# Alignment kernel: distances sent straight to their lanes in 32 DMAs, VectorE's preparation moved into its first waits

## The edit

The DRAM buffer, `receive` and the split into two parts of rows are gone. `send` now issues, for each column block and each direction of a batch, one DMA from 64 partitions of `dist` to one partition of `Dall`: 32 in all, 16 by SyncE (batches 0 and 2), 8 by GpSimd (batch 1), 8 by ScalarE (batch 3). The scan waits, at step 2q, for block q of all batches. VectorE's preparation, which stood between the last distances and the scan, is split into four functions placed between its first operations; GpSimd's clearing of `gather` and `place_row` is written as 32-bit words and comes earlier; `identh`, which nothing read, is dropped.

```diff
--- before.py
+++ after.py
@@ -116,7 +116,6 @@
         ident = sb("ident", [P, P])
         minus = sb("minus", [P, P])
         identb = sb("identb", [P, P], BF16)
-        identh = sb("identh", [P, P], F16)
         ones = sb("ones", [P, P])
         onesh = sb("onesh", [P, 1], F16)
         neghalf = sb("neghalf", [P, B])
@@ -148,7 +147,6 @@
         csq = sb("csq", [P, B])
         dist = sb("dist", [P, B, S])
         Dall = sb("Dall", [P, T, W + 1])
-        lane_rows = nc.dram_tensor("lane_rows", [QB, 2 * B, HS, W], F32, kind="Internal").ap()
 
         RN, MN = (T + 1) * (W + 1), T * (W + 1)
         arena = sb("arena", [P, RN + MN])
@@ -220,7 +218,7 @@
         lane_c, consts, dall_init = sem("lane_c"), sem("consts"), sem("dall_init")
         x_in = [sem(f"x_in{b}") for b in range(B)]
         c_in = [sem(f"c_in{b}") for b in range(B)]
-        sent, dall, minus_r, xnT2_r = sem("sent"), [[sem(f"dall{q}{c}") for c in range(2)] for q in range(QB)], sem("minus_r"), sem("xnT2_r")
+        dall, minus_r, xnT2_r = [[sem(f"dall{q}{c}") for c in range(2)] for q in range(QB)], sem("minus_r"), sem("xnT2_r")
         w_in, gates_in, small_in, late_in = sem("w_in"), sem("gates_in"), sem("small_in"), sem("late_in")
         room_r, bbh_r, std_r, sq1_r, psum0_r, wsum0_r, ws0_r, ws3_r, spread_r = (sem(n) for n in (
             "room_r", "bbh_r", "std_r", "sq1_r", "psum0_r", "wsum0_r", "ws0_r", "ws3_r", "spread_r"))
@@ -298,20 +296,14 @@
         AIDED = NE - 2
         expert = [E if s == SHARED else s - (s > SHARED) for s in range(NE)]
 
-        def send(eng, b):
+        def send(eng, b, blocks):
 
             eng.wait_ge(dst_r, 2 * b + 2)
-            eng.dma_start(lane_rows[:, 2 * b:2 * b + 2, :, :].rearrange("q s r w -> (s r) q w"),
-                          dist[:, b, :].rearrange("p (q w) -> p q w", w=W)).then_inc(sent, 16)
-
-        def receive(eng, q, c):
-
-            eng.wait_ge(sent, 16 * B)
-            eng.wait_ge(dall_init, 2)
-            a, z = PARTED[c], PARTED[c + 1]
-            eng.dma_start(Dall[q::SIDE, LAG * q + a:LAG * q + z, 1:W + 1], lane_rows[q, :, a:z, :]).then_inc(dall[q][c], 16)
-
-        PARTED = (0, 16, HS)
+            for q in blocks:
+                for s in range(2):
+                    lane = QUAD * b + SIDE * s + q
+                    eng.dma_start(Dall[lane:lane + 1, LAG * q:LAG * q + HS, 1:W + 1],
+                                  dist[HS * s:HS * s + HS, b, W * q:W * q + W]).then_inc(dall[q][0 if eng is nc.gpsimd else 1], 16)
 
         @block.sync
         def _(sync):
@@ -322,11 +314,11 @@
             sync.dma_start(w1f[:, :, E, :], sW1.rearrange("(k p) h -> p k h", p=P)).then_inc(w1_in, 16)
             for k in range(KT):
                 sync.dma_start(w1f[:, k, 0:E, :], rW1[:, P * k:P * k + P, :].rearrange("e p h -> p e h")).then_inc(w1_in, 16)
-            for b in range(B - 1):
-                send(sync, b)
-            for c in range(2):
-                receive(sync, 0, c)
-                receive(sync, 2, c)
+            sync.wait_ge(dall_init, 2)
+            send(sync, 0, (0, 1))
+            send(sync, 2, (0, 1))
+            send(sync, 0, (2, 3))
+            send(sync, 2, (2, 3))
 
             sync.dma_start(b1row[0:E, :], rb1).then_inc(small_in, 16)
             sync.dma_start(b1row[E:NE, :], sb1.rearrange("(a h) -> a h", a=1)).then_inc(small_in, 16)
@@ -349,7 +341,7 @@
             sync.wait_ge(o_out, 16 * B)
         READY = 7
         SELECT = 7
-        LANE = 14
+        LANE = 13
         B_LOADS = 9
 
         @block.gpsimd
@@ -365,7 +357,7 @@
             nc.gpsimd.tensor_scalar(minus[:, :], ident[:, :], -float(DM), None, ALU.mult).then_inc(minus_r, 1)
             nc.gpsimd.iota(steps[:, :, :], pattern=[[int(STEP), GROUP * S]], base=0, channel_multiplier=0,
                            allow_small_or_imprecise_dtypes=True).then_inc(consts, 1)
-            nc.gpsimd.memset(gather[:, 0, :, :], 0.0).then_inc(room_r, 1)
+            nc.gpsimd.memset(gather[:, :, :, :].rearrange("p k q l -> p (k q l)").bitcast(F32), 0.0).then_inc(room_r, 1)
 
             def root_of(b):
 
@@ -383,15 +375,13 @@
 
             root_of(0)
             token_norms(0)
+            nc.gpsimd.memset(place_row[:, :, :].rearrange("p r m -> p (r m)").bitcast(F32), 0.0).then_inc(room_r, 1)
             root_of(1)
             token_norms(1)
             root_of(2)
             root_of(3)
             token_norms(2)
             token_norms(3)
-            nc.gpsimd.memset(gather[:, 1, :, :], 0.0).then_inc(room_r, 1)
-            nc.gpsimd.memset(place_row[:, :, :], 0.0).then_inc(room_r, 1)
-
             nc.gpsimd.tensor_scalar(xsq[:, :], mv[:, :, 1], float(DM), None, ALU.mult).then_inc(xsq_r, 1)
 
             nc.gpsimd.memset(avg[:, :], -0.5 / DM).then_inc(avg_r, 1)
@@ -400,9 +390,8 @@
                            allow_small_or_imprecise_dtypes=True).then_inc(consts, 1)
             pool.wait_ge(rs, B)
             nc.gpsimd.tensor_tensor(std[:, :], var2[:, :], rstd[:, :], ALU.mult).then_inc(std_r, 1)
-            for c in range(2):
-                receive(pool, 1, c)
-                receive(pool, 3, c)
+            pool.wait_ge(dall_init, 2)
+            send(pool, 1, range(QB))
 
             count = [0]
 
@@ -568,7 +557,8 @@
                     evacuate_x(2)
             for b in range(B):
                 roots(b)
-            send(act, B - 1)
+            act.wait_ge(dall_init, 2)
+            send(act, B - 1, range(QB))
 
             def gate_tanh():
                 act.wait_ge(gates_in, 16 * 2)
@@ -1108,9 +1098,61 @@
                 dve.wait_ge(xnT_ps, b + 1)
                 nc.vector.tensor_copy(xnT[:, b, :], pXT[b % 2]).then_inc(xnT_r, 1)
 
+            def lane_parts():
+                dve.wait_ge(consts, 4)
+                nc.vector.tensor_scalar(pint[:, 0:1], pidx[:, :], SIDE - 1, None, ALU.bitwise_and).then_inc(lanes, 1)
+                nc.vector.tensor_scalar(pint[:, 1:2], pidx[:, :], SIDE, None, ALU.bitwise_and).then_inc(lanes, 1)
+                nc.vector.tensor_scalar(pint[:, 2:3], pidx[:, :], LANES - 2, None, ALU.bitwise_and).then_inc(lanes, 1)
+                nc.vector.tensor_copy(pf[:, :], pidx[:, :]).then_inc(lanes, 1)
+                nc.vector.tensor_copy(identb[:, :], ident[:, :]).then_inc(lanes, 1)
+                dve.wait_ge(lanes, 3)
+                nc.vector.tensor_copy(plane[:, 0:3], pint[:, 0:3]).then_inc(lanes, 1)
+                dve.wait_ge(lanes, 6)
+                nc.vector.tensor_scalar(corner[:, :], plane[:, 0:1], 0.0, BIG, ALU.not_equal, ALU.mult).then_inc(lanes, 1)
+                nc.vector.tensor_scalar(sgn[:, :], plane[:, 1:2], STEP / SIDE, -0.5 * STEP, ALU.mult, ALU.add).then_inc(lanes, 1)
+                nc.vector.tensor_scalar(off[:, :], plane[:, 1:2], -STEP * S / SIDE, STEP * (S - 0.5), ALU.mult, ALU.add).then_inc(lanes, 1)
+
+            def first_rows():
+                nc.vector.tensor_scalar(lower[:, 0:1], pf[:, :], float(HS), -2.0, ALU.is_ge, ALU.mult).then_inc(lanes, 1)
+                nc.vector.memset(R[:, 0, :], BIG).then_inc(ready0, 1)
+                nc.vector.memset(M[:, 0:LAG, 0:1], BIG).then_inc(ready0, 1)
+                nc.vector.memset(endB[:, 0:1], BIG).then_inc(ready0, 1)
+                nc.vector.memset(wpart[:, 1, :], 0.0).then_inc(ready0, 1)
+                nc.vector.memset(down_diag[:, :, 0:1], 0.0).then_inc(ready0, 1)
+                nc.vector.memset(onesh[:, :], 1.0).then_inc(ready0, 1)
+                dve.wait_ge(lanes, 10)
+                nc.vector.tensor_scalar(lower[:, 1:2], lower[:, 0:1], -STEP * (S - 1.0) / 2, None, ALU.mult).then_inc(lanes, 1)
+                nc.vector.tensor_scalar(lower[:, 0:1], lower[:, 0:1], 1.0, None, ALU.add).then_inc(lanes, 1)
+                dve.wait_ge(ready0, READY - 1)
+                nc.vector.tensor_copy(R[:, 0, 0:1], corner[:, :]).then_inc(lanes, 1)
+
+            def gathers():
+                dve.wait_ge(room_r, 2)
+                heads = ident[:, :].rearrange("p (l u) -> p l u", u=SIDE)
+                for kind, value in enumerate((1.0, LEFT)):
+                    nc.vector.tensor_scalar(gather[:, kind, :, P - LANES:P], heads[:, :, 0:QB].rearrange("p l q -> p q l"), value, None,
+                                            ALU.mult).then_inc(sel_r, 1)
+
+            def placings():
+                nc.vector.tensor_reduce(owner[:, :, :], ident[:, :].rearrange("p (g b s) -> p s g b", b=B, s=2), AX.X, ALU.add).then_inc(sel_r, 1)
+                nc.vector.tensor_scalar(neg[:, :], ident[:, :], -1.0, None, ALU.mult).then_inc(sel_r, 1)
+                nc.vector.memset(cf[:, :, :], 1.0).then_inc(ready0, 1)
+                dve.wait_ge(sel_r, 3)
+                home = place_row[:, 0, 0:1]
+                nc.vector.tensor_copy(bass.AP(home.tensor, home.offset, [list(home.ap[0]), [P + 1, GROUP], [GROUP, 2 * NG]]),
```

(71 more changed lines are left out.)

## The computation

```python
x = x + tanh(g_xattn) * align(ctx, layernorm(x))      # per batch, 128 x 256
x = x + tanh(g_ffn) * moe(layernorm(x))               # 8 experts, top 2, and a shared one

def align(small, large):                              # dynamic time warping
    D = sqrt(max(|a|^2 + |b|^2 - 2 a b, 0))           # 128 x 128
    R[i, j] = D[i, j] + min(R[i-1, j], R[i, j-1], R[i-1, j-1])
    path = backtrack(R)                               # argmin of the three, from the far corner
    return sum of small[i] over the path's (i, j), scattered to row j
```

## Where the time went without the edit

| what | value |
|---|---|
| time, median of 3 runs | 106.79 us (105.9 to 106.89) |
| the profiled execution: span | 104.0 us (cores 102.9 to 104.0) |
| VectorE busy | 89.6 us, 86% |
| TensorE busy | 79.0 us, 76% |
| ScalarE busy | 64.3 us, 62% |
| GpSimd busy | 44.0 us, 42% |
| chain that ended last | VectorE 56%, ScalarE 12%, TensorE 11%, DMA 10% |

### Its profile

How to read it: one execution, slowest core, us unless ns; L and a number is a source line. 1 busy time by engine, 2 the same in 40 slices (tenths; PEclk the granted TensorE clock), 3 DMA queues, 4 the chain that set the end, 5 groups by cost and what they waited for, 6 DMA issues and landing times.

```text
span 104.0 us, 2202 instructions; the slowest of 8 cores (102.9 to 104.0 us)
## 1 busy us (share of the span) xinstructions
PE 79.0 (76%) x581; PEld 57.5 (55%) x581; DVE 89.6 (86%) x558; ACT 64.3 (62%) x126; POOL 44.0 (42%) x90
## 2 busy tenths in 40 slices
PE   3989872339999635796866498768999999999930
PEld 3977862229866423255345396545554666558620
DVE  5569791999999999999999988879689999999880
ACT  0926839699135777329999900025579799999500
POOL 7758909840000006830124089300406488546830
PEclk9999996555899997558999999999999999999996
DMA  2969531879000000000000000000000000000023
GB/s 81 212 175 319 119 53 31 82 155 292 19 3 0 0 3 6 3 0 0 0 0 3 3 12 1 0 0 0 0 6 0 0 0 3 0 0 0 6 81 121
DMA packets 9280, 4.66 MB, mean 45 GB/s; under 512 B 4154, under 2 KB 9220, under 8 KB 9268
## 3 DMA queue, kind: packets, MB, share of 16 engines
q1 hardware_dynamic: 7716, 3.53, 14.8%
q10 hardware_dynamic: 1392, 0.85, 2.7%
q0 software_dynamic: 160, 0.14, 0.8%
HBM read 3.70 MB, written 0.79 MB: 43 GB/s over the span
## 4 chain that ended last, share of the span: by engine, by line
DVE 56%; ACT 12%; PE 11%; DMA 10%; issue 5%; POOL 1%; DVEq 1%; SPq 1%; POOLq 0%
DVE arena L1202 10%; DVE arena L1215 9%; DVE arena L1212 6%; DMA xt<-x 5%; DVE junk L1284 5%; DVE DF L1184 5%; ACT arena L733 4%; DVE LF L1189 4%; ACT Dall L740 4%; ACT turned L743 3%; DMA Dall<-lane_rows 3%; DVE arena L1352 2%; PE bank L1009 2%; DMA lane_rows<-dist 2%; PE bank L1068 1%
## 5 line engine op out<-in xcount | busy, mean ns | idle before, releaser
L1212 DVE TENSOR_TENSOR_SCAN arena<-arena,Dall 128x33 f32<-128x33 f32 x70 | 15.5, 221 | 2.2 <-DMA Dall<-lane_rows 2.2
L901 PE MATMUL bank<-DF,gather 128*128 128x128 f16 x64 | 11.0, 237 | 6.6 <-DVE LF L1189 6.6
L774 PE MATMUL bank<-ident,ones 128*128 128x128 f32 x66 | 11.6, 318 | 3.5 <-POOL ones L363 1.8
L1202 DVE TENSOR_TENSOR arena<-arena 128x32 f32<-128x32 f32 x70 | 13.9, 199 | 0.0
L1068 PE MATMUL bank<-w,Dall 128*128 128x256 f16 x108 | 13.1, 273 | 0.2 <-POOL Dall L415 0.2
L1418 DVE SCALAR_TENSOR_TENSOR xt<-bank,gout,xt 128x256 f32<-128x256 f32 x30 | 12.4, 477 | 0.7 <-PE bank L1068 0.7
L415 POOL TENSOR_TENSOR Dall<-turned,Dall 128x512 f16<-128x512 f32 x9 | 10.5, 1165 | 5.6 <-ACT turned L743 4.0
L1009 PE MATMUL bank<-xT,w 128*128 128x512 f16 x54 | 12.5, 380 | 0.3 <-ACT xT L538 0.3
L901 PEld LDWEIGHTS bank<-DF,gather 128*128 128x128 f16 x64 | 6.8, 107 | 10.7 <-DVE DF L1184 8.6
L774 PEld LDWEIGHTS bank<-ident,ones 128*128 128x128 f32 x66 | 10.3, 225 | 4.0 <-POOL ones L363 1.8
L1068 PEld LDWEIGHTS bank<-w,Dall 128*128 128x128 f16 x108 | 10.0, 98 | 3.3 <-POOL Dall L415 0.9
(11 more groups left out here) (270 smaller groups left out, 208.9 us busy)
## 6 DMA issues: line engine op xcount, KB each, us to landing
w1f<-L_ffn_rW SPq DMA_DIRECT2D x2, 512.0 KB, 7.0
w2f<-L_ffn_rW SPq DMA_DIRECT2D x1, 1024.0 KB, 6.8
xt<-x SPq DMA_DIRECT2D x4, 128.0 KB, 4.4
ct<-ctx ACTq DMA_DIRECT2D x4, 128.0 KB, 4.6
out<-xt SPq DMA_DIRECT2D x2, 128.0 KB, 2.3
out<-xt ACTq DMA_DIRECT2D x2, 128.0 KB, 2.4
lane_rows<-dist SPq DMA_DIRECT2D x3, 64.0 KB, 1.8
w1f<-L_ffn_sW SPq DMA_DIRECT2D x1, 128.0 KB, 5.4
```

What stands on the lines that cost most here:

```text
L774: nc.tensor.matmul(o, ones[:, :], ident[:, :], start=True, stop=True)
L901: mm = nc.tensor.matmul(pFlags[:, :, W * q:W * q + W], gather[:, kind, q, lanes_of], flags[:, rows, :], start=(n == 2 and kind == 0), stop ...
L1202: nc.vector.tensor_tensor(M[:, t, 1:W + 1], R[:, t, 1:W + 1], R[:, t, 0:W], ALU.min).then_inc(mrow, 1)
L1212: nc.vector.tensor_tensor_scan(R[:, t + 1, :], M[:, t, :], Dall[:, t, :], BIG, ALU.min, ALU.add).then_inc(costs, 1)
```

## Forecast, written ahead of the run

Two DMA trips in a row were taken to bind the kernel between the last square root and the scan; step 6 coming 1.65 us earlier, nearly all reaching the end, gave 106.8 - 1.5 = 105.3 us, range 104.1 to 107.3.

## On the chip

Run time went up by 2.5%.

The changed kernel takes 108.61 us (median of 4 runs, 108.49 to 109.31) against 106.48 us for the kernel before (4 runs, 105.9 to 106.89). It became slower. The ratio, taken from the fast runs alone, in which no die runs at a lower clock than the other, is 1.025 (95% interval 1.0209 to 1.0291); the medians of all runs give 1.020.

What follows compares the result with a forecast made beforehand.

Steps and rivals of the forecast that it cites:

- Two DMA trips in a row bind the start of the scan: Before scan step 0: store issued at 13.35 lands 1.84 us later, only then loads issue; scan starts at 18.09.
- Issuing decides when the seventh step can run: Scan step 6 needs block 3: SyncE's last of 16 DMAs issued at 17.6, at 0.45 us each; step at 19.6, not 21.26.
- A short DMA lands like the old store, in 1.84 us: Landing time of the new DMAs on SyncE: 1.84 us, so its last, issued at 17.6, lands at 19.5.
- The scan can start 2.4 us earlier, at 15.6: Scan step 0: block 0 needs one trip, issue at 13.35, second issue 0.39 later, 1.84 to land: about 15.6.
- GpSimd's eight start their last at 16.8 and land at 19.4: GpSimd's queue: eight DMAs from near 11.7 at 0.73 us each, last starts at 16.8, landing estimated at 2.6 us.
- From there on the gain or loss reaches the end: After scan step 6: VectorE's scan sets the pace until 54.6, so nearly all of the 1.65 us gain reaches the end.
- The strongest way to the other side: SyncE's queue: 0.69 us per issue, last issued at 21.4, step 6 2 us later, kernel 108.8 us; slower given 0.17.

## Afterwards

### Why the prediction was wrong

The main cause of the 2.5%: SyncE issues 16 of the 32 DMAs one after another, one every 0.66 us, so the last leaves at 21.0 us on the slowest core (median of the cores 21.5). It lands at about 24.5 there (median 23.6), and the seventh step of VectorE's scan, the first that needs all column blocks, waits for it. By the medians that step starts at 23.78, against 21.13 before. Cut into twice as many DMAs with the same bytes, the kernel took 118.21 us (one run), 9.6 more, and that step came 9.6 us later; with four DMAs handed from SyncE to GpSimd it took 106.84 instead of 108.61; with half of the rows left out of each DMA it still took 108.41 (one run).

Point by point:

- *Two DMA trips in a row bind the start of the scan.* Right. With those trips put back and the moved preparation kept, the kernel took 105.85 us, 0.9988 of the kernel before (0.9953 to 1.0023), and the scan started at 17.86. Moving the preparation has no effect of its own beyond 0.5%.
- *Issuing decides when the seventh step can run.* Right as a mechanism, and its price is the term that was mis-sized. The prediction took an estimate of 0.45 us for one short DMA on SyncE, between 0.39 for an old store and 0.69 for an old load, and got 17.6 for the last issue. The trace of the slowest core shows 21.0, 3.4 us later, in three parts. SyncE no longer waits for the third batch's distances, as it is late already: that DMA goes out at 13.6, not 12.7. The next eleven come at 0.63 (0.585 for a median issue, 0.04 between two), which adds 2.0 us. And one of them takes 1.07, 0.5 more; on six other cores one takes 1.17 to 1.77.
- *A short DMA lands like the old store, in 1.84 us.* Nearly right for the DMA that counts at the seventh step: SyncE's last landed in 1.98 to 2.02 us on seven cores, and in 3.45 only on the slowest. Wrong for those before it: while the other engines issue too, SyncE's landings reach 3.6 to 4.1 us. The prediction had no term for that.
- *The scan can start 2.4 us earlier, at 15.6.* Wrong; it started at 18.75, 0.66 later than before. The sum followed ScalarE's queue alone. The step was released through SyncE's, where the third batch's first block is issued after four DMAs of the first batch: its second half goes out at 14.2 and lands 4.1 us later, the latest landing of block 0. The 0.5 us from there to the step's start are not explained; they are there on the other cores too. With half of the rows, and landings of 2.0 us in the median, the scan started at 16.75 instead of 18.34 (medians of the cores), so 1.6 us of this miss is the longer landing.
- *GpSimd's eight start their last at 16.8 and land at 19.4.* The last started at 16.2 and landed 3.7 us later, at about 20.0, 0.6 late; it decided nothing.
- *From there on the gain or loss reaches the end.* Right: 3.27 us at the seventh step, 3.04 at the last scan step, 2.6 in the span.
- *The strongest way to the other side: 0.69 us for each issue, the seventh step 2 us later, 108.8 us.* This is nearly what happened (108.61), and it was given 0.17. The price was that of the old loads, on the queue in question and into the same tile; 0.45 was preferred without a row of its own. Its last issue at 21.4 and landing at 23.2 agree with the 21.5 and 23.6 of the median core. In part that is luck: the 0.69 was four issues in 2.77 us, of which the median one took 0.578, and it matched because one long issue made up for the shorter price of the rest.

The Trainium skill, page "DMA: Bandwidth & Descriptors", section "Issuing engines are not separate DMA queues", says that issuing from several engines at once saves only the time that a sequencer takes to initiate a DMA, "which is usually small relative to the DMA itself". Here it was not small: 0.6 us for each issue beside landings of 2.0 to 4.1, and moving four issues to another engine brought 1.8 us. The trace agrees that the time on the sequencer is what is saved: SyncE's last issue came 3.34 us sooner. Part of that was lost again, as its landing grew from 2.0 to about 4.0 us beside the other queues.

### What to carry to other kernels

Before one round trip is replaced by many small DMAs, multiply their number on the busiest queue by the interval that the trace shows for the nearest form on that queue, and set the time of the last issue plus a landing against the step that needs it. A trip saved at the front (1.84 us here) is worth three issues of 0.6 us. Take the landing from a row with as much in flight: the same DMA landed in 2.0 us alone and in 3.6 and more beside two busy queues. Merging DMAs is no sure remedy either: half as many, with twice the pieces, took 108.05 us, as landings grew to 6 us and issues to 2.4.

### What the runs showed of the hardware

- The issue of a DMA from 64 partitions to one lane took SyncE 0.585 us, ScalarE 0.602 and GpSimd 0.532 (medians); with 32 pieces instead of 64 it was 0.592, 0.613 and 0.496. The store of a whole batch, 512 pieces in one DMA, had taken ScalarE 0.39. More pieces did not make an issue longer, up to a point.
- That point showed with 128 pieces to two lanes in each DMA: later issues took up to 2.42 us on SyncE and 1.87 on ScalarE, and GpSimd's landings grew from 3.6 to 6.0. With 64 pieces to two lanes issues stayed at 0.51 to 0.75 on SyncE. By the Trainium skill, page "DMA: Bandwidth & Descriptors", section "Why a DMA increments its semaphore by 16 and not by 1", a DMA uses the largest number of DMA engines up to 16 that divides the slowest dimension of both sides; by that rule the estimate for two lanes is 2. No row here shows how many engines a DMA ran on, and two lanes alone did not slow the kernel (108.67 us against 108.61).
- Late in a queue one issue took far longer than its neighbours of the same form: 1.07 to 1.77 us on SyncE on seven of the eight cores of the changed kernel, and 1.27 to 1.97 on all eight where each DMA had half of the rows, there beside a long one of 0.97 to 1.74 on ScalarE within 1.1 us. With twelve instead of 16 DMAs on SyncE there was none above 0.64. What holds them up stays open.
- Time to landing grew where 64 pieces in a DMA and other busy queues came together. In the changed kernel SyncE's first DMA, issued 1.2 us before any other engine's, landed in 1.99 to 2.03 us on five of the eight cores, and its last, issued 2.9 us or more after any other engine's, in 1.98 to 2.02 on seven; between them the longest took 3.6 to 4.1 at the same form. With 32 pieces in each, the median over the three queues was 2.0 us instead of 3.0, though they were as busy.
- The Trainium skill, the same page, section "Anatomy of one DMA — SWDGE (gpsimd) path", puts the fixed cost on that path at about 2.0 us whatever the size. GpSimd's DMAs with 32 pieces took 1.8 us (median), near that; those with 64 pieces, 8 KB, took 3.4 beside the other two queues, where the measurement decides.
